# Attention scores of a one-core decoder layer in four 64x64 quarter tiles of TensorE

## What was changed

KBD is replaced by plain transposed keys, kT and KT, without zeros. A score matmul takes 64 queries of one head of one sequence, from 64 partitions, as weights and streams that head's 64 keys; the two heads of a block write two banks, the two sequences the two halves of the partitions. The two half blocks of scores become one block, and the order of heads within a row of scores changes with it, which the layout of the output weights follows. The key copies of two partition halves become one copy, the memsets of KBD go, banks are handed out anew (the key transposes share bank 6 with scores, the values go to banks 4 and 5), and several steps change places in each engine's order.

```diff
-        KBD = sb("KBD", [P, 2, PB, NBLK, P])
+        kT = sb("kT", [P, 2, P])
+        KT = sb("KT", [P, 2, NBLK, P])
...
+        S_BANK = (5, 6)
...
-            for h in range(2):
-                r = slice(h * DH, (h + 1) * DH)
-                copy(KBD[r, :, :, 2 * c:2 * c + 2, r].rearrange("d p s a k -> d (p s) a k"),
-                     bank[CHUNK_BANK[c]][r, :].rearrange("d (a s k) -> d s a k", a=2, k=SEQ))\
-                    .then_inc(b[f"kbd{c}"], 1)
+            copy(KT[:, :, 2 * c:2 * c + 2, :], bank[CHUNK_BANK[c]][:, :].rearrange("d (a p q) -> d p a q", a=2, p=2))\
+                .then_inc(b[f"kT{c}"], 1)
...
-            V.memset(KBD[:, :, :, 0, :], 0.0)
             V.memset(VBD[:, :, :, 0, :], 0.0).then_inc(zeroed, 1)
-            V.memset(KBD[:, :, :, 1:NBLK, :], 0.0).then_inc(b["zero"], 1)
...
-                for k in range(HBLK):
-                    for s in range(PB):
-                        m = M(bank[6][s * SEQ:(s + 1) * SEQ, k * P:(k + 1) * P],
-                              QT[:, p, c * HBLK + k, s * SEQ:(s + 1) * SEQ], KBD[:, p, s, 0, :],
-                              start=False, stop=(k == HBLK - 1))
-                m.then_inc(a["s"], 1)
+                pe.wait_ge(a["kn"], t + 1)
+                if later(t, 1):
+                    pe.wait_ge(a["exp"], 2 * t - 1)
+                nc.tensor.transpose(bank[6][:, 0:P], kn[:, :, :].rearrange("q s d -> q (s d)"), ident[:, :])\
+                  .then_inc(a["knT"], 1)
+
+            def scores(t, p):
+                pe.wait_ge(a["kT"], t + 1)
+                pe.wait_ge(a["qT"], 2 * t + 2)
+                if later(t, 1):
+                    pe.wait_ge(a["exp"], 2 * t)
+                for h in range(2):
+                    M(bank[6 + h][:, :], ident_b[:, :], causal[:, :, :].rearrange("q h k -> q (h k)"), start=True, stop=False)
+                for k in range(NBLK):
+                    for h in range(2):
+                        r = slice(h * DH, (h + 1) * DH)
+                        for s in range(PB):
+                            m = M(bank[6 + h][s * SEQ:(s + 1) * SEQ, k * SEQ:(k + 1) * SEQ],
+                                  QT[r, p, k, s * SEQ:(s + 1) * SEQ], kT[r, p, s * SEQ:(s + 1) * SEQ],
+                                  start=False, stop=(k == NBLK - 1))
+                        if k == NBLK - 1:
+                            m.then_inc(a["s"], 1)
...
-                M(bank[0 if s else 7][:, :], VBD[:, p, s, 0, :], PT[:, s * HW:(s + 1) * HW], start=True, stop=True)\
+                M(bank[4 + s][:, :], VBD[:, p, s, 0, :], PT[:, s * HW:(s + 1) * HW], start=True, stop=True)\
                     .then_inc(a["o"], 1)
...
-            def b_s(t, p, c):
-                pe.wait_ge(b["qT"], 2 * (t - p) + 2 * c + 2)
-                for n in (2 * c, 2 * c + 1):
-                    pe.wait_ge(b[f"kbd{n}"], t - p + 2)
-                if later(t, 1) or c:
-                    pe.wait_ge(b["sub"], 2 * t + c)
+            def b_s(t, p):
+                pe.wait_ge(b["qT"], 2 * (t - p) + 4)
+                for n in range(4):
+                    pe.wait_ge(b[f"kT{n}"], (t - p) // 2 + 1)
+                if later(t, 1):
+                    pe.wait_ge(b["sub"], 2 * t)
+                if later(t, 2):
+                    pe.wait_ge(b["pT"], 2 * (t - 1))
+                for k in range(NBLK):
+                    for h in range(2):
+                        r = slice(h * DH, (h + 1) * DH)
+                        for s in range(PB):
+                            q = slice(s * SEQ, (s + 1) * SEQ)
+                            m = M(bank[S_BANK[h]][q, k * SEQ:(k + 1) * SEQ], QT[r, p, k, q], KT[r, p, k, q],
+                                  start=True, stop=True)
+                        if k == NBLK - 1:
+                            m.then_inc(b["s"], 1)
...
-                for k in range(HBLK):
-                    for s in range(PB):
-                        m = M(bank[6][s * SEQ:(s + 1) * SEQ, k * P:(k + 1) * P],
-                              QT[:, p, c * HBLK + k, s * SEQ:(s + 1) * SEQ], KBD[:, p, s, c * HBLK + k, :],
-                              start=True, stop=True)
-                m.then_inc(b["s"], 1)
...
-                stage_of(lambda t, q: scores(t, q, 0), i, p, 1)
                 stage_of(lambda t, q: p_T(t, q, 0), i, p, 2)
                 stage_of(lambda t, q: p_T(t, q, 1), i, p, 2)
                 stage_of(x_T, i, p, -1)
-                stage_of(lambda t, q: scores(t, q, 1), i, p, 1)
+                stage_of(scores, i, p, 1)
```

More of the change, by code:

```diff
@@ L210, in decoder @@
         til_to = yS[:, 0:NE * NE].rearrange("p (a e) -> p a e", a=NE)
-        xin = KBD[:, :, :, :, :].rearrange("p a b c d -> p (a b c d)")[:, 0:XB * ROW]\
+        xin = KT[:, :, :, :].rearrange("p a b c -> p (a b c)")[:, 0:XB * ROW]\
             .rearrange("p (b d) -> p b d", b=XB)
@@ L250, in decoder @@
             "stats", "rstd", "xn", "xT_ps", "xT", "xhi", "xlo", "kv", "q", "sq", "vS", "v", "ssq", "pow",
-            "cap", "qn", "kn", "knT", "kbd", "qT_ps", "qT", "s", "exp", "sum", "norm", "pT_ps", "pT",
+            "cap", "qn", "kn", "knT", "kT", "qT_ps", "qT", "s", "exp", "sum", "norm", "pT_ps", "pT",
             "o", "oT", "y", "yS", "y1", "yrstd", "yn", "yr", "z1", "zrstd", "x1")}
         b = {n: sem("b_" + n) for n in (
-            "vo", "vo_hi", "vo_lo", "zero", "ctx", "chi", "clo", "xs", "xT_ps", "xhi", "xlo", "q", "qT",
-            "k", "kbd0", "kbd1", "kbd2", "kbd3", "u", "u0", "u1", "u2", "u3", "s", "max", "sub", "exp", "norm", "sum",
+            "vo", "vo_hi", "vo_lo", "ctx", "chi", "clo", "xs", "xT_ps", "xhi", "xlo", "q", "qT",
+            "k", "kT0", "kT1", "kT2", "kT3", "u", "u0", "u1", "u2", "u3", "s", "max", "sub", "exp", "norm", "sum",
             "pT_ps", "pT", "y", "r", "rb", "z1", "zrstd", "x2")}
@@ L291, in score_bank @@
         def score_bank(g):
-            return 1 if g == G - 1 else 5
+            return 1 if g == G - 1 else 4
         def place_bank(g):
-            return 1 if g == G - 1 else 5
+            return 1 if g == G - 1 else 4
         LATE_SENDS = {2: 2, 4: 4, 6: 5, 8: 6, 10: 7}
@@ L669, in squares @@
             def squares(t, p):
-                act.wait_ge(a["kv"], t + 1)
                 if later(t, 1):
                     act.wait_ge(a["ssq"], t)
+                for c in range(2):
+                    act.wait_ge(a["q"], 2 * t + c + 1)
+                    nc.scalar.activation(wide[:, c * HW:(c + 1) * HW], bank[2 + c][:, :], ACT.Square)\
+                      .then_inc(a["sq"], 1)
+                act.wait_ge(a["kv"], t + 1)
                 nc.scalar.activation(wide[:, W:W + DH], bank[1][:, 0:DH], ACT.Square).then_inc(a["sq"], 1)
@@ L676, in squares @@
                 nc.scalar.activation(vS[:, p, :], bank[1][:, DH:2 * DH], ACT.Copy).then_inc(a["vS"], 1)
[L677 to L680, removed]
             def q_T(t, p):
-                act.wait_ge(a["knT"], t + 1)
                 if later(t, 2):
                     act.wait_ge(a["s"], 2 * (t - 1))
[L686 to L690, removed]
                 for c in range(2):
@@ L694, in q_T @@
                                          bank[4 + c][:, :], ACT.Copy).then_inc(a["qT"], 1)
+                act.wait_ge(a["knT"], t + 1)
+                nc.scalar.activation(kT[:, p, :], bank[6][:, 0:P], ACT.Copy).then_inc(a["kT"], 1)
             def exp_half(t, p, c):
@@ L699, in exp_half @@
                 act.wait_ge(a["s"], 2 * t + c + 1)
-                nc.scalar.activation(PR[:, p, c * HW:(c + 1) * HW], bank[6][:, :], ACT.Exp, scale=16.0)\
+                nc.scalar.activation(PR[:, p, c * HW:(c + 1) * HW], bank[6 + c][:, :], ACT.Exp, scale=16.0)\
                   .then_inc(a["exp"], 1)
@@ L717, in o_T @@
                 nc.scalar.activation(OT[:, :, s * SEQ:(s + 1) * SEQ],
-                                     bank[0 if s else 7][:, :].rearrange("d (a q) -> d a q", a=NBLK), ACT.Copy)\
+                                     bank[4 + s][:, :].rearrange("d (a q) -> d a q", a=NBLK), ACT.Copy)\
                   .then_inc(a["oT"], 1)
@@ L738, in body @@
                 stage_of(y_evac, i, p, 3)
-                stage_of(lambda t, q: exp_half(t, q, 0), i, p, 1)
                 stage_of(lambda t, q: p_T(t, q, 0), i, p, 2)
@@ L742, in body @@
                 stage_of(x_T, i, p, -1)
+                stage_of(lambda t, q: exp_half(t, q, 0), i, p, 1)
                 stage_of(lambda t, q: exp_half(t, q, 1), i, p, 1)
@@ L783, in b_exp, with b_pT @@
                 nc.scalar.activation(v, v, ACT.Exp, scale=DH ** -0.5).then_inc(b["exp"], 1)
-            def b_pT(t, p):
+            def b_pT(t, p, c):
                 if later(t, 1):
                     act.wait_ge(b["y"], t)
[L788 to L791, removed]
+                act.wait_ge(b["pT_ps"], 2 * t + c + 1)
+                nc.scalar.activation(PT[:, c * HW:(c + 1) * HW], bank[4 + c][:, :], ACT.Copy).then_inc(b["pT"], 1)
             def cross(i, p):
@@ L797, in cross @@
```

(122 more changed lines are left out.)

## What the kernel has to compute

```python
def _L0_attn_ref(x, g1, Wq, Wkv, Wout, g2):
    xn = layernorm(x, g1)
    q = xn @ Wq.T
    kv = xn @ Wkv.T
    k, v = (kv[..., :DIM_HEAD], kv[..., DIM_HEAD:])
    q = q.reshape(b, n, HEADS, DIM_HEAD).transpose(0, 2, 1, 3)
    ...
    q, k = (l2norm(q), l2norm(k))
    ...
    sim = jnp.einsum('bhid,bjd->bhij', q, k)
    sim = jnp.where(causal_mask, max_neg, sim)
    attn = jax.nn.softmax(sim.astype(jnp.float32), axis=-1).astype(sim.dtype)
    out = jnp.einsum('bhij,bjd->bhid', attn, v)
    ...
    return layernorm(out, g2)

def _L0_xattn_ref(x, context, Wq, Wk, Wv, Wo, bo):
    q = (x @ Wq).reshape(b, n, h, d).transpose(0, 2, 1, 3)
    k = (context @ Wk).reshape(b, -1, h, d).transpose(0, 2, 1, 3)
    v = (context @ Wv).reshape(b, -1, h, d).transpose(0, 2, 1, 3)
    sim = jnp.einsum('bhid,bhjd->bhij', q, k) * scale
    attn = jax.nn.softmax(sim, axis=-1)
    ...
```

## The kernel as it stood

| | before |
|---|---|
| time, median of 3 runs | 898.27 us (897.75 to 898.97) |
| profiled execution | 902.16 us, span 900.4 us |
| TensorE matmul busy | 847.4 us (94%) |
| TensorE weight load busy | 692.2 us (77%) |
| VectorE busy | 679.4 us (75%) |
| ScalarE busy | 612.2 us (68%) |
| GpSimd busy | 453.4 us (50%) |
| chain that ended last | TensorE 83%, VectorE 8% |

### One profiled run, no edit

One profiled execution on the slowest core, in us unless ns is written; L12 is line 12 of the kernel. 1 busy time (PEld: TensorE's weight loads), 2 busy tenths in 40 slices (PEclk: granted clock), 3 DMA queues, 4 the chain that ended last, 5 costly groups with the idle time before them and its releaser, 6 DMA issues.

```text
span 900.4 us, 22453 instructions
## 1 busy us (share of the span) xinstructions
PE 847.4 (94%) x7228; PEld 692.2 (77%) x7260; DVE 679.4 (75%) x2101; ACT 612.2 (68%) x1412; POOL 453.4 (50%) x441
## 2 busy tenths in 40 slices
PE   4799999999999998899999999999999989999996
PEld 3577777777777776788788888888888868878962
DVE  5777888888888885788988888888888965643425
ACT  2567777767777775677677777776777667665645
POOL 5456666666666562222143434344443437774543
PEclk9899999999999999999999999999999999999999
DMA  7499997000000000000000000000000037767746
GB/s 252 87 156 158 160 155 101 0 0 0 0 0 0 0 1 3 5 6 7 5 21 15 21 15 17 18 18 17 16 20 12 19 109 214 227 204 226 219 130 236
DMA packets 69381, 64.61 MB, mean 72 GB/s; under 512 B 5702, under 2 KB 54985, under 8 KB 69168
## 3 DMA queue, kind: packets, MB, share of 16 engines
q1 hardware_dynamic: 62592, 51.42, 27.7%
q0 software_dynamic: 4624, 9.61, 3.0%
q10 hardware_dynamic: 2080, 2.49, 0.9%
HBM read 35.37 MB, written 28.58 MB: 71 GB/s over the span
## 4 chain that ended last, share of the span: by engine, by line
PE 83%; DVE 8%; issue 3%; DMA 3%; ACT 2%; POOL 1%; SPq 0%; ACTq 0%; DVEq 0%; POOLq 0%
PE bank L1470 9%; PE bank L1471 7%; PE bank L1472 7%; PE bank L1522 7%; PE bank L1551 7%; PE bank L1644 7%; PE bank L1557 6%; PE bank L1668 6%; PE bank L1772 6%; PE bank L1535 4%; PE bank L1782 3%; PE bank L1510 3%; PE bank L1656 3%; PE bank L1762 2%; DVE mx L1075 1%
## 5 line engine op out<-in xcount | busy, mean ns | idle before, releaser
L397 ACT COPY VBD<-bank 64x512 f32<-64x512 f32 x192 | 111.4, 580 | 32.3 <-PE bank L1472 29.6
L573 POOL TENSOR_TENSOR PR<-PR,rL 128x1024 f32<-128x1024 f32 x32 | 60.8, 1899 | 113.2 <-DVE rL L1088 113.2
L541 POOL TENSOR_TENSOR PR<-PR,rL 128x1024 f32<-128x1024 f32 x32 | 61.1, 1908 | 104.6 <-DVE rL L992 104.6
L536 POOL TENSOR_TENSOR rq<-ssq,mhalf 128x17 f32<-128x17 f32 x32 | 99.1, 3097 | 14.5 <-DVE ssq L954 14.4
L634 POOL DMA_INDIRECT zbuf<-PT,KBD x71 | 69.7, 982 | 41.9 <-ACT PT L886 28.8
L1401 DVE SCALAR_TENSOR_TENSOR stage<-bank,b_now,early 128x128 f32<-128x128 f32 x142 | 43.6, 347 | 53.0 <-ACT early L878 48.6
L624 POOL DMA_INDIRECT xbuf<-xg,slot x64 | 65.0, 1016 | 35.8 <-DVE xg L1275 23.1
L1772 PE MATMUL bank<-xT,w_now 128*128 128x128 f32 x568 | 76.8, 279 | 1.7 <-DMA w_now<-in_wl 1.6
L1644 PE MATMUL bank<-KBD,QT 128*64 128x128 f32 x1024 | 69.9, 278 | 6.6 <-DVE PR L1079 6.6
L1772 PEld LDWEIGHTS bank<-xT,w_now 128*128 128x128 f32 x568 | 73.3, 200 | 2.4 <-issue 2.2
L1522 PE MATMUL bank<-KBD,QT 128*64 128x128 f32 x1024 | 70.0, 279 | 4.8 <-issue 0.4
(11 more groups left out here) (255 smaller groups left out, 2422.1 us busy)
## 6 DMA issues: line engine op xcount, KB each, us to landing
w_now<-in_wl SPq DMA_DIRECT2D x71, 256.0 KB
xbuf<-blank SPq DMA_DIRECT2D x1, 17160.0 KB, 119.3
KBD<-xbuf SPq DMA_DIRECT2D x71, 65.0 KB
VBD<-zbuf SPq DMA_DIRECT2D x4, 512.0 KB, 5.1
out<-X SPq DMA_DIRECT2D x8, 256.0 KB, 2.3
cT<-in_ctxT ACTq DMA_DIRECT2D x16, 96.0 KB, 1.9
zbuf<-PT,KBD POOLq DMA_INDIRECT x71
wl_sb<-in_wl POOLq DMA_DIRECT2D x1, 1024.0 KB, 9.2
```

Source lines behind the costliest of these rows:

```text
L397: u = copy(VBD[h * SEQ:(h + 1) * SEQ, p, s, lo:lo + blocks, :], bank[CHUNK_BANK[c]][s * SEQ:(s + 1) * SEQ, :].rearrange("k (a d) -> k a d" ...
L536: nc.gpsimd.tensor_tensor(rq[:, :], ssq[:, :], mhalf[:, 0:HEADS + 1], ALU.pow).then_inc(a["pow"], 1)
```

## Timing with the edit

Slower: a run takes 2.6% more time than it did.

The changed kernel takes 921.34 us (median of 8 runs, 915.73 to 922.55) beside 897.19 us for the kernel before: ratio 1.0255, 95% interval 1.0232 to 1.0277. It is slower by 24 us, although TensorE has less to do.

The account below looks back on a forecast made before the run. The prediction took TensorE to bound both attention stages, so only the score block's time on it counted. About 0.19 us saved per tile, 12 us over 64 tiles, gave 886 us, range 842 to 925; faster 0.53, same 0.09, slower 0.38.

Parts of the forecast that it names:

- TensorE was busy 98 to 99% of both stages: Self- and cross-attention: TensorE busy 98.4 of 100 and 119.2 of 120 us, so VectorE's smaller copies and moved waits save nothing.
- a new wait: Both attention stages: the exception allowed to VectorE's part being off the path, if one stops TensorE; no size given.
- The score block: Scores on TensorE, 2.19 us per block: about two instructions at once, 64 at 0.032 us, again 2.05 us; about 0.030 expected.
- the sum: Scores in both attention stages: slightly more overlap and one pause fewer save about 0.19 us per tile, 12 us over 64.
- The strongest way to the slower side: Scores: four quarters' weight loads do not overlap, 0.064 us per instruction, 131 us more, 1029 us; slower in all 0.38.
- The other case: Scores: all four quarters run together, block about 1.0 us, 65 us saved, 833 us; no chance of its own given.

## Afterwards

### Why the prediction was wrong

The main cause of the slower time is not the quarter tiles. It is two moves in VectorE's cross-attention order that came with them: the low parts of the context (what is left of the float32 values after ScalarE has rounded them) ahead of the first maximum of the scores, and the low parts of the transposed rows behind the second softmax half. With both undone and all else of the change kept, the kernel took 876.26 us, 2.5% less than before; with the two moves alone made in the kernel before, it took 952.24 us against 898.57 us. So 45 us of the measured 921.34 us are the order, and the rest of the change gains 22 us (31 us if both are compared in the new order). How much of that gain is the quarter tiles and how much the smaller key copies, the new banks and the other new orders was not separated. The measured time lies inside the stated range of 842 to 925 us, but that is luck: the prediction went for a faster kernel, and what it held against that was weight loads, not an order of VectorE.

- **That TensorE was busy 98 to 99% of both stages, so that VectorE's part was off the path: the step that failed.** The prediction allowed for "a new wait", and gave it neither a place nor a price; its way to the slower side was weight loads. TensorE set the time only as long as everything it waits for came in time. VectorE, though only 85% busy, executes its steps in program order, and one step that waits holds back all behind it: in one turn of the changed kernel VectorE waited 2.81 us for ScalarE, the last 2.1 us of that with finished scores in front of it, and TensorE then 2.04 us for VectorE. Over all pairs the two new waits cost TensorE 30.8 and 22.2 us. The first could be foretold from the whole diff, of which the part shown leaves VectorE's order out: a step whose operand comes from ScalarE (cT_hi) moved ahead of the step that frees a bank, and in the trace before ScalarE was in eight copies and made that operand only at 584.41 us, 2.9 us after a score block began at 581.47 us:

```profile
579.48 4.77 ACT L397 COPY VBD<-bank 64x512 f32<-64x512 f32 x8 [2.61 <-PE bank L1472]
...
581.47 1.09 PE L1644 MATMUL bank<-KBD,QT 128*64 128x128 f32 x16
...
584.41 0.49 ACT L764 ACTIVATE cT_hi<-cT 96x128 fp32r<-96x128 f32 x2
```

- **The score block, said to stay near 2 us a tile because the two instructions of a matmul follow each other in one quarter: mis-sized.** It fell from 2.19 to 75.2 / 64 = 1.18 us, scores from 139.9 to 75.2 us: a saving of 65 us, where the sum had 12. The four quarters do run together: 64 instructions went by in 1.10 us, and one after the other they would take about 3.6 us (an estimate: a full 128x128 instruction of the kernel before advances in 0.112 us, half as many columns in 0.056 us, 64 times).
- **The strongest way to the slower side, weight loads that do not overlap (1029 us): wrong cause.** The changed kernel is slower, yet its score weight loads are busy 33.5 us in self-attention, against 54.6 us, although there are twice as many; 2048 loads of 137 ns each, 281 us one after the other, lie within these 33.5 us. The Trainium skill, page "TensorEngine Tiling (Array Packing)", section "Key Properties", says that different tiles can load weights and multiply in parallel; these figures agree.
- **The other case, 833 us if all four quarters run, "as VectorE has that room": wrong as well.** The quarters ran and the time did not come. In self-attention 32 us less score work shortened the stage by 9 us, because a second loop was almost as long as TensorE's work. One turn of it, in the timeline of the changed kernel (start, duration, engine, line, what, and in brackets the idle time before it and what ended that):

```profile
260.47 1.21 DVE L979 TENSOR_REDUCE L<-PR 128x16 f32<-128x1024 f32 x1
...
262.04 1.90 POOL L540 TENSOR_TENSOR PR<-PR,rL 128x1024 f32<-128x1024 f32 x1 [3.51 <-DVE rL L981]
...
264.41 0.57 POOL L545 TENSOR_TENSOR rs<-ve,mhalf 128x1 f32<-128x1 f32 x1
...
265.11 0.35 DVE L998 SCALAR_TENSOR_TENSOR r<-yg,rs,X 128x128 f32<-128x128 f32 x1 [1.03 <-POOL rs L545]
...
266.28 0.35 DVE L931 TENSOR_SCALAR xn<-X,mv,rs 128x128 f32 x1
...
266.68 0.33 PE L1471 MATMUL bank<-ident,xn 128*128 128x128 f32 x1 [0.80 <-DVE xn L931]
```

  VectorE's row sum releases GpSimd's division; GpSimd's small powers stand behind the division; VectorE waits for one of them, then makes the rows xn that TensorE waits for, and its next row sum comes after that in its order. With half of the division left out, which is 0.87 us less on GpSimd, self-attention fell from 307 to 286 us and the whole kernel from 921 to 897 us. Both engines have idle time in this loop (VectorE is at 83%, GpSimd at 64% of the stage): a busy share does not show room. The trace before has the same loop:

```profile
259.47 0.38 DVE L1009 SCALAR_TENSOR_TENSOR r<-yg,rs,X 128x128 f32<-128x128 f32 x1
...
268.51 0.57 POOL L546 TENSOR_TENSOR rs<-ve,mhalf 128x1 f32<-128x1 f32 x1
```

  From the residual r to the end of the power that the next r needs it took 269.08 - 259.47 = 9.6 us of a turn of about 9.9 us. So about 0.3 us a turn was to be had, some 10 us over 32 tiles (an estimate), and the stage gave 9. In cross-attention, with both moves undone, the stage took 349 us, 18 us less than the 367 us before, for 33 us less score work; there 15.3 us of waits for two other steps of VectorE (the low parts of the context and a copy of values) took most of the rest.
- **The clock, in no term of the sum.** With the waits TensorE's granted clock fell in part. The windows view of the changed kernel around one such wait in cross-attention (stretch, its length, busy time of TensorE's matmuls and weight loads, VectorE, ScalarE and GpSimd with their counts, granted clock, DMA share and rate): first the wait, then 0.9 us of work, then the stretch behind it.

```profile
591.90:594.00 2.10, 0.06 (x2) 0.07 (x2) 1.97 (x5) 1.50 (x5) 0.00 (x0) 1.00 0.00 0
594.00:594.90 0.90, 0.90 (x8) 0.90 (x9) 0.80 (x5) 0.90 (x3) 0.00 (x0) 1.00 0.00 0
594.90:598.30 3.40, 3.40 (x18) 3.40 (x17) 2.64 (x5) 2.45 (x6) 0.57 (x1) 0.50 0.00 0
```

  For 3.4 us the clock was 0.50, the level of 1.2 GHz. The trace has nine such stretches in cross-attention, against 31 waits of the two kinds, so not every wait was followed by one. Over cross-attention the clock averaged 0.96, and with both moves undone 1.00. TensorE's busy time in the stage without the scores rose from 357.7 - 69.9 = 287.8 to 336.7 - 37.2 = 299.5 us, 12 us more for the same work. With both moves undone it is 329.0 - 38.0 = 291.0 us: 8.5 of the 12 us go with the lower clock, and 3 us are there at the full clock too.

The sum for cross-attention: -33 us of scores, +46 us of waits for VectorE (53.0 against 6.6), +12 us of other busy time (8.5 of them with the lower clock) give +25 us; measured are +24 us.

### What to carry to other kernels

When a change shortens the work of the busiest engine, look for the loop through the other engines that is nearly as long, by what each step waits for in program order, and not by busy shares. Price each reordering in a diff as its own change: a step that waits for another engine, moved ahead of the step that frees a bank, hands its whole wait to whoever needs the bank. A wait on TensorE may cost more than its length, as work behind it can run at the lower clock.

### What the runs showed of the hardware

- Four 64x64 quarters ran together with float32 operands: 64 matmul instructions, each with its own weight load, went by in 1.10 us in the chain of waits, 17 ns each. Half tiles of 64 columns took 1.02 us / 16 = 64 ns for an instruction that streams twice as many columns. The Trainium skill, page "TensorE: Matmul & The Clock Gate", section "Wait — 56ns, not 53.3ns?", says of back-to-back matmuls that start-to-start never drops below about 25 ns, and does not speak of tiles there; across four quarters it was 17 ns on average, so that figure is no bound for tiled instructions.
- An idle time of 2.04 us on TensorE, inside a stage in which it is otherwise busy, was followed, after 0.9 us of work, by 3.4 us at half the clock.
